# Row maxima of attention scores: one instruction over two PSUM banks instead of one per bank

### What does this kernel compute?

```python
xn = _modulate(_layernorm(x, ln1_w, ln1_b), shift_a, scale_a)   # shift, scale from t_emb @ wt_attn + bt_attn
q, k, v = ...                                                   # xn @ w + b, split into heads
scores = jnp.einsum('bhqd,bhkd->bhqk', q, k) / math.sqrt(hd)
attn = jax.nn.softmax(scores, axis=-1)
out = jnp.einsum('bhqk,bhkd->bhqd', attn, v)
x = residual + (out.transpose(0, 2, 1, 3).reshape(B, S, D) @ wo + bo)
xn = _modulate(_layernorm(x, ln2_w, ln2_b), shift_f, scale_f)   # from t_emb @ wt_ffn + bt_ffn
h = jax.nn.gelu(xn @ w1 + b1, approximate=False)
x = x + (h @ w2 + b2)
```

### What does the change do?

The two banks of natural scores become one tensor of two neighbouring banks (as do the two of transposed scores, which are used as before). In even slots TensorE makes two natural tiles, in odd slots none. VectorE reads both with one maximum instruction per two slots and writes two columns of `neg_max`. `max_done` counts pairs, so every wait on it is halved; TensorE waits for the maximum of the pair before, not for that of the tile two back.

```diff
-        ps = [whole.enter_context(nc.psum_tensor(f"ps{i}", [P, 512], F32)) for i in range(8)]
+        st_pair, s_pair = (whole.enter_context(nc.psum_tensor(f"{name}_pair", [P, 2, 512], F32)) for name in ("st", "s"))
+        ps = [pair[:, e, :] for pair in (st_pair, s_pair) for e in range(2)]
+        ps += [whole.enter_context(nc.psum_tensor(f"ps{i}", [P, 512], F32)) for i in range(4, 8)]
         ST, S, G, TR, U = ps[0:2], ps[2:4], ps[4:6], ps[6], ps[7]
...
                             if last_heads:
-                                wait(pe, max_done, 64 * NB)
+                                wait(pe, max_done, 32 * NB)
...
                         rel, h = (t + 4) // NH, (t + 4) % NH
-                        if rel in live:
-
-                            m = 64 * (b + rel) + SUB * h + s
-                            wait(pe, max_done, m - 1)
+                        if rel in live and tau % 2 == 0:
+
+                            wait(pe, max_done, 32 * (b + rel) + (SUB * h + s) // 2)
                             if s == 0:
                                 wait(pe, stack_landed[h % RING], 3 * DMA * (2 * (b + rel) + h // RING + 1))
-                            pe.matmul(S[tau % 2][:], r(stack[0:96, 0, h % RING, s * P:(s + 1) * P]),
-                                      r(stack[0:96, 1, h % RING, :]), start=True, stop=True).then_inc(s_ready, 1)
+                            for e in range(2):
+                                pe.matmul(S[e][:], r(stack[0:96, 0, h % RING, (s + e) * P:(s + e + 1) * P]),
+                                          r(stack[0:96, 1, h % RING, :]), start=True, stop=True).then_inc(s_ready, 1)
...
                             if kind == "neg":
-                                wait(pe, max_done, 64 * (b + rel) + 8 * n + 8)
+                                wait(pe, max_done, 32 * (b + rel) + 4 * n + 4)
...
-                        if rel in live:
+                        if rel in live and tau % 2 == 0:
 
                             bb = b + rel
-                            wait(dve, s_ready, 64 * bb + SUB * h + s + 1)
+                            wait(dve, s_ready, 64 * bb + SUB * h + s + 2)
                             if s == 0 and h % 2 == 0:
                                 wait(dve, neg_turned, 8 * bb + h // 2 - 1)
-                            dve.tensor_reduce(neg_max[:, h // 2 % 2, h % 2, s:s + 1], S[tau % 2][:], AX.X,
+                            dve.tensor_reduce(neg_max[:, h // 2 % 2, h % 2, s:s + 2], s_pair[:], AX.X,
                                               ALU.max, negate=True).then_inc(max_done, 1)
```

### What did one profiled run look like?

The page is one execution under the profiler, slowest core; times in us unless marked ns, Lnnn a source line. Parts: engine busy times, 40 slices in busy tenths (PEclk is TensorE's granted clock), DMA queues, the critical chain, the costliest instruction groups (busy, mean ns, idle before and its releaser), DMA issues.

```text
span 484.8 us, 7667 instructions; the slowest of 8 cores (477.4 to 484.8 us)
## 1 busy us (share of the span) xinstructions
PE 444.4 (92%) x1926; PEld 326.1 (67%) x1926; DVE 320.3 (66%) x504; ACT 253.5 (52%) x456; POOL 142.6 (29%) x113
## 2 busy tenths in 40 slices
PE   5876999998899998899996968999998999999997
PEld 4255167776577766677762636788887888888885
DVE  2351469989898987879889884745538665433433
ACT  0353128888788878587787836532213533333310
POOL 5158002451231346635456332131068000000000
PEclk9799599999899999899999879999999999999999
DMA  7778162343406163341513130652121244233102
GB/s 196 239 192 284 45 149 81 78 90 84 94 17 145 29 140 114 79 99 34 133 25 110 33 90 12 185 175 89 49 81 45 95 167 173 88 102 116 43 2 87
DMA packets 28538, 49.57 MB, mean 102 GB/s; under 512 B 6608, under 2 KB 6736, under 8 KB 28496
## 3 DMA queue, kind: packets, MB, share of 16 engines
q1 hardware_dynamic: 28496, 49.08, 36.1%
HBM read 29.92 MB, written 2.10 MB: 66 GB/s over the span
## 4 chain that ended last, share of the span: by engine, by line
PE 71%; DVE 11%; issue 6%; DMA 5%; ACT 4%; SPq 2%; DVEq 0%; ACTq 0%
PE ps L605 17%; PE ps L499 17%; PE ps L530 6%; PE ps L443 5%; PE ps L395 5%; PE ps L521 4%; PE ps L481 4%; PE ps L417 4%; PE ps L483 4%; DMA stack<-staging 3%; PE ps L453 3%; DVE p_lo L872 3%; DVE neg_max L911 2%; DMA wt_raw_attn<-wt_attn 2%; SPq L1202 1%
## 5 line engine op out<-in xcount | busy, mean ns | idle before, releaser
L1070 POOL TENSOR_TENSOR p_lo<-p_full,p_hi 128x512 fp32r<-128x512 f32 x48 | 69.2, 1443 | 151.3 <-ACT p_full L745 150.7
L911 DVE TENSOR_REDUCE neg_max<-ps 128x1 f32<-128x512 f32 x128 | 86.4, 682 | 32.2 <-PE ps L530 31.8
L738 ACT ACTIVATE p_hi<-ps 128x512 fp32r<-128x512 f32 x128 | 77.0, 602 | 36.8 <-PE ps L521 36.0
L605 PE MATMUL ps<-w_ring,p_hi 128*128 128x512 f32 x384 | 92.0, 389 | 1.3 <-DVE p_hi L1006 1.3
L605 PEld LDWEIGHTS ps<-w_ring,p_hi 128*128 128x128 f32 x384 | 72.0, 188 | 16.7 <-issue 1.7
L745 ACT ACTIVATE p_full<-ps 128x512 f32<-128x512 f32 x128 | 76.4, 597 | 0.0
L872 DVE TENSOR_TENSOR p_lo<-p_full,p_hi 128x512 fp32r<-128x512 f32 x80 | 66.3, 830 | 4.7 <-ACT p_full L745 4.6
L530 PE MATMUL ps<-stack 96*128 96x512 f32 x128 | 54.8, 433 | 9.0 <-DMA stack<-staging 4.9
L481 PE MATMUL ps<-p_hi,v_op 128*65 128x512 f32 x128 | 53.7, 420 | 9.1 <-DVE p_lo L872 7.3
L1004 DVE CAST p_hi<-p_full 128x512 fp32r<-128x512 f32 x32 | 15.6, 487 | 63.5 <-PE ps L605 59.6
L521 PE MATMUL ps<-stack 97*128 97x512 f32 x128 | 53.6, 419 | 1.1 <-DMA stack<-rows 0.6
(11 more groups left out here) (125 smaller groups left out, 551.8 us busy)
## 6 DMA issues: line engine op xcount, KB each, us to landing
raw<-w SPq DMA_DIRECT2D x64, 256.0 KB, 2.8
stack<-staging SPq DMA_DIRECT2D x96, 128.0 KB, 2.4
halves<-u_sb SPq DMA_DIRECT2D x56, 64.0 KB, 2.0
wt_raw_attn<-wt_attn SPq DMA_DIRECT2D x4, 512.0 KB, 10.4
wt_raw_ffn<-wt_ffn SPq DMA_DIRECT2D x4, 512.0 KB, 16.2
xz<-x_part SPq DMA_DIRECT2D x2, 1024.0 KB, 6.1
xz<-x_part SPq DMA_DIRECT2D x2, 512.0 KB, 5.7
w_raw_k<-wk SPq DMA_DIRECT2D x2, 512.0 KB, 13.0
```

The costliest lines, as they stand in the source:

```text
L605: last = pe.matmul(ACC[q][:], r(hid[:, 2 * (i % 2) + a, q * P:(q + 1) * P]), r(w2_ring[:, i % FRING, d, :]), start=(c == 0 and j == 0), st ...
L738: act.activation(r(p_hi[:, tau % 4, :]), ST[tau % 2][:], ACT.Exp, scale=SCALE)
L911: dve.tensor_reduce(neg_max[:, h // 2 % 2, h % 2, s:s + 1], S[tau % 2][:], AX.X, ALU.max, negate=True).then_inc(max_done, 1)
L1070: pool.tensor_tensor(r(p_lo[:, kt, :]), p_full[:, kt, :], p_hi[:, kt, :], ALU.subtract).then_inc(split_pool, 1)
```

### How fast was the old version?

| | |
|---|---|
| median of 3 runs | 487.53 us (484.07 to 488.24) |
| profiled execution | 486.31 us |
| its span, slowest core (core 1) | 484.8 us (cores: 477.4 to 484.8) |
| PE busy | 444.4 us, 92% of the span |
| DVE (VectorE) busy | 320.3 us, 66% |
| ACT (ScalarE) busy | 253.5 us, 52% |
| POOL (GpSimd) busy | 142.6 us, 29% |
| natural scores (L530) | 128 matmuls of 96x512, from 48.7 to 259.9 us |
| transposed scores (L521) | 128 matmuls of 97x512, from 69.9 to 293.1 us |

### What was predicted before the run?

TensorE was taken to set the pace between 70 and 293 us, VectorE close behind. Two terms of 1.4 us, taken as 2.5 us, gave 487.5 - 2.5 = 485.0 us, 8 times in 10 between 480.0 and 491.0.

### What happened to the run time?

The edit saved 0.55% of the run time.

Over 20 runs of each kernel the time fell from 486.94 to 484.15 us. The ratio is 0.9945 with a 95% interval of 0.9928 to 0.9962, so about 2.7 us less (1.8 to 3.5). The forecast was 485.0 us. In some executions the cores of one die, or of both, run at a lower clock and take longer; the medians count these too, while the ratios, and the means of clocks and spans over the runs, leave them out.

A forecast was written before the change was run, and what follows sets the result against it.

The forecast's parts named there:

- VectorE close behind: Between 70 and 293 us, TensorE sets the pace, busy 24.92 of 25.00 us in one stretch; VectorE 24.71 of 25.10.
- What the pair saves: VectorE's maxima: a pair costs 1.17 us against 1.36, so 0.2 us saved in each of 64 pairs, 12 us.
- The part that arrives: Of 12 us of VectorE's time, most is not on the path; 2.5 us expected to arrive.
- the share that the maximum has on the chain: Between 70 and 293 us, 9 us of maxima on the chain are about 7 pairs, worth 1.4 us.
- one stretch in which VectorE was full: The stretch where VectorE is full holds some 7 more pairs, worth again 1.4 us.
- The uneven slots: One score matmul more in even slots, one fewer in odd; ScalarE's two banks of transposed scores should absorb that; no size.
- the room for the splits: Neighbouring splits of the probabilities fall mostly in odd slots, where VectorE now has room; no size given.
- The lost second buffer: TensorE waits an extra 0.5 us in 14 of 64 pairs: 7 us, 494.5 us; slower by over 1% had 0.18.

### Why was the prediction right, and where two of its terms were off?

**The main cause.** The kernel is faster because VectorE reads each pair of tiles with one instruction and not with two. With the new order kept in every other respect, and each pair read by two single maxima one behind the other, the kernel took 487.33 us, 1.0014 times the kernel before (0.9994 to 1.0034); with one instruction for each pair it takes 484.15 us, 0.9945 times (0.9928 to 0.9962). So 64 instructions fewer are worth about 0.7%, 3.4 us, and the new order by itself nothing that can be measured. TensorE's granted clock does not explain the difference: as the mean over the runs and their cores it is 0.976 in both kernels with the new order (0.971 before). Part of the way is seen in the traces: TensorE's waits for the maximum are 7.8 us in sum with two single maxima and 6.0 us with one for each pair (means of the eight cores).

**VectorE is near enough to the pace that its time counts in part.** The prediction said that TensorE sets the pace with VectorE close behind, and that only a part of what VectorE saves arrives. That held. In the kernel before, with its order untouched, maxima over 448 columns instead of 512 (and a halved softmax scale) took 8.2 us off their busy time, and the time fell to 0.9896 of that of the kernel before (0.9864 to 0.9927): some 5 us (3.6 to 6.6) of 8.2 arrived.

**What the pair saves was taken too large.** The prediction priced the second 512 columns at 487 ns, by a cast of 512 columns, and so a pair at 1.17 us, 0.2 us saved in each and 12 us in all. A pair takes 1218 ns on the mean and a single maximum 682 ns, so the second bank costs 536 ns. The busy time of the maxima fell from 86.4 to 77.9 us, 8.5 us and not 12. And half of this is no saved time: two single maxima one behind the other overlap and take 1.29 us together, so joining them takes 0.07 us off a pair, 4.2 us in all (82.1 to 77.9). The cast was the wrong neighbour: it is another operation, and it reads SBUF where the maximum reads PSUM. The Trainium skill (VectorE: DVE Perf Modes, section "The TRN2 errata — SBUF-src ops pay a fixed extra latency per instruction") gives (N + 151) / 0.96 ns for a float32 tensor_tensor; taken over to this maximum, as an estimate, that is 691 ns for 512 columns and 1224 ns for 1024. The trace agrees within 9 ns: the medians are 682 and 1224 ns.

**The part that arrives was taken too small.** The prediction let 2.5 of its 12 us arrive, 21%. It counted 1.4 us for the share that the maximum has on the chain and 1.4 us for one stretch in which VectorE was full, and took the 2.8 us as 2.5 without a reason. Measured with the order kept, 3.4 of the 4.2 us arrived, some 80%, and of the 8.2 us that shorter maxima saved in the old order some 5. (The 2.7 us of the whole change against the 8.5 us of busy time, 32%, mix the joining with the order.) So the saving was taken three times too large and the part that arrives four times too small; that 485.0 us came out beside 484.15 us is luck in that the two errors nearly cancel. The chain was a fair guide to the mechanism and a low one to the size: shorter maxima also let the split behind them start earlier and meet GpSimd's work less (mean of a split 830 ns before, 762 ns after, 770 ns in the kernel before with maxima of 448 columns).

**The uneven slots were put at nothing.** The prediction expected TensorE's new order to be absorbed. In sum it was, but by effects that nearly cancel: it had named the wait for the pair and the room for the splits, not that one would pay for the other, and not the clock. With the new order and two single maxima, TensorE's waits for the maximum rise from 2.9 to 7.8 us (means of the eight cores). Against that, VectorE's splits are held up less (785 ns on the mean, 830 before), and TensorE's granted clock is higher (0.976 as the mean over the runs, 0.971 before).

**The lost second buffer.** The strongest way to slower was that TensorE would wait for the one pair of banks, 7 us of it. It waited 5.4 us in 11 places, after 3.8 us in 7. In a pair read from the trace the maximum ended at 187.65 us and TensorE came back to its banks at 188.95, 1.3 us later, since the maximum stands right behind the matmuls in the same slot. The fear had substance: with TensorE's pairs kept and one single maximum in each slot, so that the second of a pair comes behind the work of the odd slot, TensorE waited 21 times, 19.4 us in sum, and the kernel took 498.48 us, 2.6% more than before.

**A reading that would have misled.** Compared slot by slot, the traces of before and after part by 3.0 us between slots 64 and 80 of 128 (32.1 us before, 29.1 after), just where the kernel before has splits held up behind GpSimd (one of them takes 1.82 us instead of 0.68) and, on seven of eight cores, a fall of TensorE's clock to half, and not earlier. That suggests that the new order, which keeps the two apart, is the cause. With the new order and two single maxima that stretch is short too (29.4 us; the clock falls in it on two cores) and so are the splits (785 ns on the mean, 830 before), and yet the total is that of the kernel before: what the order wins there it has lost in the first 16 slots (26.0 us against 23.9). Taking most of GpSimd's bias additions out of that stretch of the kernel before brought 1.3 us (ratio 0.9973, 0.9957 to 0.9990), so this cost is real, but it is another one.

**Open.** Why the new order loses 1 to 2 us in the first 16 slots wasn't tried by a run. In the traces TensorE waits there for the maximum 0.2 us before, 1.1 us with the change and 1.4 us with two single maxima (means of the eight cores), which is more than half of it; and with two single maxima the clock falls there on two cores. How much of what the order wins is the clock's, and why the clock falls on some cores and not on others, isn't shown.

### What carries over to other kernels?

Where an engine is busy for nine tenths beside the one that sets the pace, count its instructions: of the time that joining two into one saved on it here, about four fifths arrived. Price the saving by the two instructions standing one behind the other, where they overlap, and not by twice the time of one. Join them at the place where both inputs come free together and let the reader follow the writer at once; a pair of buffers that is released in two places stalls the writer. And where a change moves work and shortens it too, separate the two by a run before believing the place in which the traces part.

### What did the runs show of the hardware?

One maximum over two neighbouring banks runs through the border at little or no cost: 1224 ns by the median for 1024 columns, against 682 ns for 512 and 618 ns for 448. By the means (616, 682 and 1218 ns) the last 64 columns of a bank cost 66 ns, at which rate the second bank would cost 528 ns; it costs 536.

Two maxima with no wait between them overlap: the two take 1.29 us in the trace of the kernel that has two single maxima, one behind the other, in the place of one for the pair, and not twice 0.682 us. It is not special to maxima: in the kernel before, the next instruction of VectorE, whichever it was, started ahead of the end of 103 of the 128 maxima, by 82 ns on the median. So a group's busy time falls where two of its own come to stand together (86.4 to 82.1 us here), though no instruction is shorter and, with the order alone changed, the kernel no faster.

VectorE's split of the probabilities, which reads two tiles in SBUF, took 1.82 us instead of 0.68 when it started 0.02 us after a split of GpSimd's that took 1.30 us, while the maximum of two banks took its usual 1.23 us beside such a split. The Trainium skill (SBUF — State Buffer, section "SBUF: two separate sides") says that VectorE and GpSimd lock a shared pair of ports, and that a VectorE operation with two SBUF inputs and a GpSimd operation that reads SBUF block each other in full; the trace agrees for a GpSimd instruction that starts first, with 0.54 us from the end of GpSimd's instruction to the end of VectorE's. In the kernel before, 21 of the 80 splits start while GpSimd works (means of the eight cores): they take 1.27 us on the mean and end 0.55 us behind GpSimd's instruction by the median; the others take 0.68 us.
